# A tile's quantised activations rounded, cast and transposed in two halves instead of one piece

**Trace summary.** How to read it: one execution, slowest core, us unless ns; L and a number is a source line. 1 busy time by engine, 2 the same in 40 slices (tenths; PEclk the granted TensorE clock), 3 DMA queues, 4 the chain that set the end, 5 groups by cost and what they waited for, 6 DMA issues and landing times.

```text
span 320.3 us, 5653 instructions
## 1 busy us (share of the span) xinstructions
PE 301.0 (94%) x1502; PEld 150.9 (47%) x1502; DVE 247.3 (77%) x565; ACT 214.6 (67%) x305; POOL 231.7 (72%) x298
## 2 busy tenths in 40 slices
PE   1878999999999999999999999999999999999993
PEld 1645655555555555444444444344444444444441
DVE  5899967658876688748769889898889898887591
ACT  2787569768768755444866887678667977777630
POOL 2254766248788769964677998999779999999454
PEclk9999999999999999999999999999999999999999
DMA  6989789206998487560304352544334442544403
GB/s 208 328 286 389 234 284 395 81 0 151 244 228 232 94 123 196 99 116 18 65 17 77 73 116 70 96 98 82 89 79 99 83 100 67 115 100 82 98 4 132
DMA packets 75615, 43.64 MB, mean 136 GB/s; under 512 B 66048, under 2 KB 66048, under 8 KB 75456
## 3 DMA queue, kind: packets, MB, share of 16 engines
q1 hardware_dynamic: 72784, 34.09, 44.9%
q0 software_dynamic: 2800, 9.18, 8.1%
HBM read 22.81 MB, written 4.19 MB: 84 GB/s over the span
## 4 chain that ended last, share of the span: by engine, by line
PE 49%; DVE 15%; issue 14%; POOL 7%; ACT 7%; DMA 5%; DVEq 0%; POOLq 0%; SPq 0%; ACTq 0%
PE psum L958 29%; PE psum L1018 9%; ACT STAGE L774 5%; DVE STAGE L1473 4%; POOL STAGE L547 4%; PE psum L1085 4%; PE psum L940 2%; PE psum L951 2%; PE psum L891 2%; DMA STAGE<-experts_dram 2%; DMA CT<-STAGE 2%; DVE stb L1422 2%; ACT STAGE L757 2%; POOL out_dram L574 2%; DVE sx L1445 2%
## 5 line engine op out<-in xcount | busy, mean ns | idle before, releaser
L1018 PE MATMUL psum<-WT,STAGE 128*128 128x512 bf16 x512 | 120.2, 379 | 0.3 <-DVE STAGE L1473 0.2
L547 POOL TENSOR_TENSOR STAGE<-STAGE 128x512 f32<-128x512 f32 x64 | 81.4, 1273 | 23.8 <-DVE STAGE L1473 23.1
L1018 PEld LDWEIGHTS psum<-WT,STAGE 128*128 128x128 bf16 x512 | 49.8, 98 | 60.9 <-DVE STAGE L1473 0.7
L1085 PE MATMUL psum<-WT,CT 128*128 128x512 bf16 x256 | 64.6, 379 | 1.5 <-DMA CT<-STAGE 1.3
L1473 DVE SCALAR_TENSOR_TENSOR STAGE<-psum,sx,STAGE 128x512 f32<-128x512 f32 x64 | 47.7, 747 | 9.9 <-ACT STAGE L757 8.4
L958 PE MATMUL psum<-CT,xT 128*128 x228 | 52.5, 379 | 0.8 <-DVE CT L1264 0.4
L958 PE MATMUL psum<-CT,hT 128*128 x228 | 52.3, 379 | 0.1
L774 ACT ACTIVATE STAGE<-STAGE,sh 128x2048 int16<-128x2048 f32 x15 | 30.1, 2004 | 30.2 <-DVE sh L1537 30.2
L757 ACT ACTIVATE STAGE<-psum,sx 128x512 f32<-128x512 f32 x64 | 43.0, 675 | 7.7 <-PE psum L1018 5.0
L1085 PEld LDWEIGHTS psum<-WT,CT 128*128 128x128 bf16 x256 | 24.6, 98 | 32.6 <-DMA CT<-STAGE 3.6
L1480 DVE TENSOR_REDUCE sh<-STAGE 128x1 f32<-128x1024 f32 x31 | 37.4, 1208 | 2.0 <-POOL STAGE L547 2.0
(11 more groups left out here) (164 smaller groups left out, 420.3 us busy)
## 6 DMA issues: line engine op xcount, KB each, us to landing
STAGE<-w_gate_dram SPq DMA_DIRECT2D x8, 512.0 KB, 9.5
STAGE<-w_up_dram SPq DMA_DIRECT2D x8, 512.0 KB, 9.0
STAGE<-w_down_dram SPq DMA_DIRECT2D x8, 512.0 KB, 5.0
STAGE<-experts_dram SPq DMA_DIRECT2D x3, 1024.0 KB, 8.2
STAGE<-experts_dram SPq DMA_DIRECT2D x2, 512.0 KB, 9.4
STAGE<-ln_weight_dram SPq DMA_DIRECT2D x1, 1024.0 KB, 6.1
X<-x_dram,idx POOLq DMA_INDIRECT x16, 6.2
STAGE<-STAGE SPq DMA_TRANSPOSE x16, 2.5
```

The lines of the kernel that those rows point to most:

```text
L547: nc.gpsimd.tensor_tensor(hw[par][:, c * D:(c + 1) * D], h[:, c * D:(c + 1) * D], lnw[:, c * D:(c + 1) * D], ALU.mult).then_inc(hw_ok, 1)
L1018: done_by = nc.tensor.matmul(ps[pair(n)].rearrange("p (c i) -> p c i", i=P), qxT[par][:, k, :], block_w[:, k, :, :], start=(k == 0), stop= ...
L1085: done_by = nc.tensor.matmul(d_ps[par].rearrange("p (c i) -> p c i", i=P), qT[par][:, k, :], rows_w[:, k, :, :], start=(k == 0), stop=(k = ...
```

**Old kernel.**

- time, median of 3 runs: 322.33 us (321.89 to 322.62)
- profiled execution, its time: 322.07 us
- span of its profile: 320.3 us
- busy TensorE / VectorE / GpSimd / ScalarE: 94% / 77% / 72% / 67%
- granted TensorE clock: 0.998 of full speed
- `down` (L1085), TensorE idle before it, released by the transpose into `qT`: 1.3 us in 2 waits, the longest 0.7 us
- `tile_qi` (L774), 15 of 128x2048: 2,004 ns each
- `hidden_q` (L1544), 15 of 128x2048: 693 / 698 / 902 ns (min / median / max)
- transpose into `qT` (L418), 15, issue to landing: 4.2 / 4.3 / 5.7 us (min / median / max)

**Task.**

```python
def activation_quant(x, num_bits=8):
    qn = -2 ** (num_bits - 1)
    qp = 2 ** (num_bits - 1) - 1
    xf = x.astype(jnp.float32)
    s = qp / jnp.clip(jnp.max(jnp.abs(xf), axis=-1, keepdims=True), EPS, None)
    return (jnp.clip(jnp.round(xf * s), qn, qp) / s).astype(x.dtype)

def bit_linear(x, w):
    qx = x + jax.lax.stop_gradient(activation_quant(x) - x)
    qw = w + jax.lax.stop_gradient(weight_quant(w) - w)
    return jnp.einsum('bsh,oh->bso', qx, qw)
...
    h = jax.nn.silu(bit_linear(x, w_gate)) * bit_linear(x, w_up)
    h = rms_norm(h, ln_weight)
    return bit_linear(h, w_down)
...
x = x + _L0_xattn_ref(_layernorm(x, axis=-1), ...)
x = x + _L0_ffn_ref(_layernorm(x, axis=-1), L0_ffn_w_gate, L0_ffn_w_up, L0_ffn_w_down, L0_ffn_ln_weight)
```

**Patch.** The rounding, the cast and the transpose of each tile but the last are each issued twice, on columns 0 to 1,023 and 1,024 to 2,047. `q_ok` and `qi_ok` count halves. Each half of each `qT` buffer has its own semaphore: down part 0 waits for the first half, part 2 for the second. The halves follow each other directly in each engine's order; nothing else is reordered.

```diff
-        qT_ok = [sem(f"qT_ok{i}") for i in range(2)]
+        qT_ok = [[sem(f"qT_ok{i}{half}") for half in range(2)] for i in range(2)]
...
             def tile_qT(u, par):
-                sp.wait_ge(q_ok, u + 1)
+                sp.wait_ge(q_ok, 2 * u + 1)
                 if past(u, 2):
 
                     sp.wait_ge(d_ok, u - 1)
                 else:
 
                     sp.wait_ge(y_ok, NS)
-                sp.dma_start_transpose(out=qT[par], in_=qh).then_inc(qT_ok[par], 16)
+                sp.dma_start_transpose(out=qT[par][:, 0:FK // 2, :], in_=qh[:, 0:F // 2]).then_inc(qT_ok[par][0], 16)
+                sp.wait_ge(q_ok, 2 * (u + 1))
+                sp.dma_start_transpose(out=qT[par][:, FK // 2:, :], in_=qh[:, F // 2:]).then_inc(qT_ok[par][1], 16)
...
                 if past(u, 2):
 
-                    pool.wait_ge(qi_ok, u - 1)
+                    pool.wait_ge(qi_ok, 2 * (u - 1))
...
             def tile_qi(u, par):
 
                 act.wait_ge(v_f, u + 1)
-                if past(u, 1):
-                    act.wait_ge(q_ok, u)
-                nc.scalar.activation(qi, hw[par], ACT.Copy, scale=sh[:, par, 12:13]).then_inc(qi_ok, 1)
+                for half in range(2):
+                    cols = slice(half * F // 2, (half + 1) * F // 2)
+                    if past(u, 1):
+                        act.wait_ge(q_ok, 2 * u - 1 + half)
+                    nc.scalar.activation(qi[:, cols], hw[par][:, cols], ACT.Copy, scale=sh[:, par, 12:13]).then_inc(qi_ok, 1)
...
-                elif part == 0:
-                    pe.wait_ge(qT_ok[par], 8 * (u - par) + 16)
+                elif part % 2 == 0:
+                    pe.wait_ge(qT_ok[par][part // 2], 8 * (u - par) + 16)
...
             def hidden_q(u, par):
-                dve.wait_ge(qi_ok, u + 1)
-                if past(u, 1):
-
-                    dve.wait_ge(qT_ok[1 - par], 8 * (u + par))
-                nc.vector.tensor_copy(qh, qi).then_inc(q_ok, 1)
+                for half in range(2):
+                    cols = slice(half * F // 2, (half + 1) * F // 2)
+                    dve.wait_ge(qi_ok, 2 * u + half + 1)
+                    if past(u, 1):
+
+                        dve.wait_ge(qT_ok[1 - par][half], 8 * (u + par))
+                    nc.vector.tensor_copy(qh[:, cols], qi[:, cols]).then_inc(q_ok, 1)
```

**After the run.** New time over old: 0.9975, so close to no change.

With everything in halves the kernel takes 321.28 us (321.08 to 321.55, 10 runs) against 322.11 us (321.85 to 322.62, 10 runs) on the same chips. The ratio is 0.9975, 95% interval 0.9967 to 0.9983: 0.83 us faster. The profiled execution took 321.28 us, with a span of 319.6 us against 320.3 us.

What follows compares the result with a forecast made beforehand. It took TensorE as the limit once down projections have begun. Minus 1.3 us for its waits, plus or minus 0.1 us for the last two tiles, was given as 321.2 us, 8 times in 10 between 320.4 and 322.4.

Steps and rivals of the forecast that it cites:

- the waits of 1.3 us are on the path and go: TensorE before the first quarter of a tile's down projection: two waits for transposed activations, 1.3 us over the run, are removed.
- half a transpose lands about 1.2 us sooner: DMA transpose, issue to landing: 1,024 columns in about 3.1 us by interpolation, against 4.3 us for 2,048.
- The 2.0 us in which the prediction put both steps together: First half's landing: leaving 0.8 us earlier plus landing another 1.2 us sooner, more than the longest TensorE wait.
- the first transpose leaves 0.8 us earlier: Tile of the longest wait: with rounding and cast in halves, the first transpose leaves at about 197.4 us, not 198.25 us.
- ScalarE's extra 0.2 us per tile and VectorE's work are free: Each tile: a second fixed part on ScalarE, nothing net on VectorE; both have over 1 us free per 10 us.
- in the last two tiles the changes cancel to 0.1 us: Last two tiles, where the rounding lies on the path: the changes cancel to about 0.1 us either way.
- The other side as forecast: Transposes land later, ScalarE's extra holds silus until TensorE waits for banks: 0.1 us in 14 tiles, 323.7 us; slower 0.08.

**Why the prediction was right on the way, and took too much for the gain.**

The forecast was 321.2 us, 1.1 us faster; measured were 321.28 us, 0.83 us faster. That the two times lie only 0.08 us apart is partly luck. The prediction's own sum, 322.33 us less 1.3 us, gives 321.0 us and not 321.2 us; it left out a price of about 2.0 us in the loop of VectorE and ScalarE; and it left out that single tiles of this loop can run over, as two did before, by 1.17 and 1.34 us, and none does after. The first of them is the form in which TensorE's waits reached the end. Had the second stayed, the change would by these numbers (an estimate) have cost about 0.5 us. All times within a run below are from one trace of each kernel.

**Main cause.** The change is faster because TensorE no longer stands still before the first part of a tile's down projection. Those waits were 1.32 us in the trace before and are 0.17 us after. They were on the path: with the wait taken out of the kernel before, and the transposes still done, it took 321.05 us against 322.10 us. And they went because a transpose of 1,024 columns lands 3.2 us after its issue where 2,048 columns take 4.3 us (medians): with the transposes alone in halves, the kernel took 320.90 us, faster than before by a ratio of 0.9967 (0.9954 to 0.9979). The rounding and the cast alone in halves took 322.41 us, a ratio of 1.0006 (0.9996 to 1.0015). The whole gain comes from the DMA half of the change.

**How TensorE's time reached the end.** It did not do so one for one. With the transposes alone in halves TensorE still waited 0.68 us, with the wait taken out 0 us, and yet the last tile began at nearly the same time, 300.08 and 300.01 us, against 301.37 us before. Up to the rounding at 215.65 us the kernel before is 0.10 and 0.13 us behind these two. Its next rounding comes 11.25 us later, theirs 10.07 us later, and from there to the last rounding it stays 1.27 to 1.35 us behind. In those 11.25 us a one-column operation of VectorE took 1.22 us instead of 0.15 us, because it began at 225.20 us, 0.08 us behind the start of a GpSimd product; one tile before it had begun 0.04 us ahead of the product. What came earlier in that tile fits: its second silu began 3.25 us after the rounding, just as TensorE's matmuls for it end in the trace, where it begins 3.09 us after it in the two other kernels. So TensorE, late by its waits, held the loop for 0.15 us, and the changed order of VectorE and GpSimd made more than 1 us of it. The removed wait shows that TensorE's lateness is the cause; the step from the silu to the order of the two engines is read from the traces and was not tested by itself.

**Step: the waits of 1.3 us are on the path and go.** Right: 1.15 of 1.32 us went. But taking the wait out whole was worth 1.05 us of time, not 1.3 us, and there was a third wait, of 0.29 us at 245.75 us, that the idle times don't show.

**Step: half a transpose lands about 1.2 us sooner.** Right by the medians: 1.1 us, 3.2 us instead of 4.3 us. The interpolation gave 3.1 us. In the tile of the longest wait it was less, 5.0 us instead of 5.7 us; why transposes land late there in every kernel stays open. The 2.0 us in which the prediction put both steps together came to 0.69 us there: the transposed columns landed at 203.27 us instead of 203.96 us.

**Step: the first transpose leaves 0.8 us earlier.** Short of it. Counted from the start of the rounding it leaves 0.63 us earlier (2.34 us after it instead of 2.97 us), and in the time of the run not at all (198.27 and 198.25 us), since the rounding began 0.65 us later. The first cast, reckoned at about 0.36 us, took 1.06 us, since it now starts while GpSimd multiplies: it began at 186.96 us, 0.50 us into a product that ran from 186.46 to 187.73 us, and ended 0.29 us behind that product. With GpSimd's products cut to 64 columns the same cast took 0.42 us, and the last halved tile, with GpSimd idle, took 0.43 us. Before, ScalarE's rounding and GpSimd's product ended within hundredths of a microsecond of each other in most tiles (the product at 177.17 us, the cast began at 177.17 us), so the whole cast just missed it; in the tile of the longest wait it began 0.36 us ahead of the product's end and took 0.90 us. The Trainium skill says why under "SBUF — State Buffer", section "Who interferes with whom": VectorE in a mode that uses two ports (a cast can be one) and GpSimd take a shared pair of ports for a whole instruction, and the later one waits. That the cast ends only after the product agrees with it; that it ended only 0.29 us behind it, less than the 0.43 us it takes alone, is what the records show, and those of GpSimd are rough.

**Step: ScalarE's extra 0.2 us per tile and VectorE's work are free, since both have over 1 us idle in 10 us.** This is the step that failed. The size of the extra was right (the pair takes 2.19 us, the whole 2.00 us), the worth of it was not. Idle time didn't mean slack: it lay in waits within a loop of rounding, cast or silu, product and the next rounding, and this loop, not TensorE, carried the path up to the transpose issued at 198.3 us and again over at least the last 80 us before the change (from 240.5 us on) and over the last 93 us after it (from 226.8 us on), at its end together with GpSimd. TensorE's 100% hid this, since a tile costs TensorE 10.36 us and the loop 10.08 us: the loop starts late and catches up by 0.28 us per tile. With the rounding in halves the silu behind it starts 2.10 us after the rounding and not 1.91 us. Of these 0.19 us the loop feels 0.14 us: with the rounding whole the next product begins 2.66 us after it, right behind the whole cast, in halves 2.80 us after it, when the silu is through. So the loop takes 10.22 us and catches up by half as much. TensorE was 0.99 us earlier at its last full tile (296.57 us against 297.56 us), but GpSimd began the last tile only 0.58 us earlier (300.79 us against 301.37 us).

That ScalarE's share slows the loop, and not the stretched cast, is shown from both sides. A one-column activation behind each whole rounding moved the silu from 1.91 to 2.00 us, the product from 2.66 to 2.70 us and the period from 10.08 to 10.14 us, and cost 0.86 us (321.76 against 320.90 us), of which the 14 periods make 0.80 us. Cutting the cast back to 0.42 us left the period at 10.23 us.

**The price of these two parts.** A period longer by 0.14 us is about 2.0 us over the 14 periods from the first tile's rounding to that of the last tile but one. Little of it shows in the time: with the transposes alone in halves the kernel took 320.90 us, with everything in halves 321.28 us, 0.38 us, with intervals of the two ratios that overlap. The reason is in single tiles that take over 11 us instead of 10.1 or 10.2 us. The kernel before has two of them (11.25 and 11.42 us), the one with the transposes alone in halves one (11.43 us), the one with everything in halves none, the one with rounding and cast alone in halves one (11.37 us). From that first to that last rounding it is 145.15 us before and 144.60 us with everything in halves: 2.51 us less for the two long tiles and 2.0 us more for the 14 periods. With the transposes alone in halves it is 143.94 us: one long tile less than before, and the same period. So the measured gain of the whole change is what avoided long tiles left of a slower loop.

**Step: in the last two tiles the changes cancel to 0.1 us.** Right: the first of them cost 0.13 us (9.43 us from rounding to rounding instead of 9.30 us), and in the second the rounding began 0.50 us earlier (297.40 against 297.90 us) and VectorE's next product 0.59 us earlier (299.96 against 300.55 us), a gain of 0.09 us.

**The other side as forecast:** silus held back until TensorE waits for banks. It was half right. The silus were held back and this had a price, but TensorE waited for VectorE to free a bank only once, for 0.58 us at 300.76 us in the last tile, where it had waited 0.17 us before; the price was paid in the loop's own period.

**Left open.** In each of the long tiles a short operation of VectorE stands beside a GpSimd product that began up to 0.15 us ahead of it, and takes over 1 us longer than elsewhere: a one-column operation at 225.20 us and a cast of 512 columns at 236.52 us in the kernel before (1.25 us instead of 0.26 us). In the second kind VectorE's second product behind the rounding had come 0.35 us late, in every kernel with the rounding whole; why is open. With everything in halves the one-column operation still goes ahead, by 0.01 us at 225.98 us and by 0.02 us at 236.32 us, so that it has no long tile may be chance. Which tiles become long, and whether the same ones do in every run of a kernel, was not varied by itself.

**What to carry to other kernels.**

Splitting a transfer that an engine waits for can pay by the transfer's length alone; try that part first, before the engines that feed it are split too, because each of these can pay a second fixed part. An engine at 100% tells that it is fed, not that it sets the end: follow the chain of waits through the last third of the stage and compare the period of each loop with that engine's time per tile. Before counting an instruction into idle time, see what the idle engine waits for, and what runs on the engine that it shares something with at that moment. Compare not only the usual period of a loop but look for single periods that stick out: here one tile that was 1.17 us too long was as large as the whole effect of the best kernel.

**What the runs showed of the hardware that was not expected.**

A cast of 1,024 columns from int16 to bf16 took 0.43 us with GpSimd idle and 1.06 us when it began 0.50 us into a GpSimd product of 1.27 us, so half a cast took longer than a whole one of 0.70 us that began as the product ended. Even a VectorE operation on one column with two SBUF inputs took 1.22 us beside such a product, where it takes 0.15 us elsewhere. It depends on which of the two begins first, by hundredths of a microsecond, as the timeline of the kernel before has it in two tiles; a third shows a cast of 512 columns, 0.26 us elsewhere:

```profile
215.01 0.15 DVE L1525 TENSOR_TENSOR sh<-sh 128x1 f32<-128x1 f32 x1
215.05 2.63 POOL L547 TENSOR_TENSOR STAGE<-STAGE 128x512 f32<-128x512 f32 x2
...
225.12 1.29 POOL L547 TENSOR_TENSOR STAGE<-STAGE 128x512 f32<-128x512 f32 x1
225.20 1.22 DVE L1525 TENSOR_TENSOR sh<-sh 128x1 f32<-128x1 f32 x1
...
236.37 1.25 POOL L547 TENSOR_TENSOR STAGE<-STAGE 128x512 f32<-128x512 f32 x1
...
236.52 1.25 DVE L1463 CAST STAGE<-STAGE 128x512 bf16<-128x512 int16 x1
```

The rounding behind the 1.22 us came 11.25 us after the one before it, the rounding behind the 1.25 us 11.42 us, where 10.08 us are usual.

The same section of the Trainium skill, "Who interferes with whom" on the page "SBUF — State Buffer", names this second case as well: two inputs from SBUF against a GpSimd instruction that reads SBUF; the 1.22 us agree.
